# Who copies the gather's index words: VectorE behind the sampling, in place of ScalarE

**Profile.** How to read it: one execution, slowest core, us unless ns; L and a number is a source line. 1 busy time by engine, 2 the same in 40 slices (tenths; PEclk the granted TensorE clock), 3 DMA queues, 4 the chain that set the end, 5 groups by cost and what they waited for, 6 DMA issues and landing times.

```text
span 6149.6 us, 66602 instructions
## 1 busy us (share of the span) xinstructions
PE 4273.1 (69%) x16380; PEld 2666.1 (43%) x16380; DVE 4900.6 (80%) x12981; ACT 959.6 (16%) x2075; POOL 3888.1 (63%) x4115
## 2 busy tenths in 40 slices
PE   4867777777677767776777677767776444469776
PEld 2434444444444444444444444444444333344332
DVE  6888889888898889888988898888888655657554
ACT  1211111111111111111111111111111111100000
POOL 0077777777777777777777777777777777720000
PEclk9988899999899889998988899989898777769999
DMA  7978777788787778877888788777777555549999
GB/s 268 313 252 268 257 260 258 260 268 269 240 276 260 258 256 278 261 259 247 270 268 268 241 271 266 257 260 241 235 232 228 160 160 159 160 169 384 421 421 412
DMA packets 931609, 1612.85 MB, mean 262 GB/s; under 512 B 80944, under 2 KB 605872, under 8 KB 929456
## 3 DMA queue, kind: packets, MB, share of 16 engines
q0 software_dynamic: 196608, 537.13, 26.5%
q10 hardware_dynamic: 595968, 536.90, 25.7%
q1 hardware_dynamic: 138928, 537.74, 25.6%
HBM read 1074.58 MB, written 536.87 MB: 262 GB/s over the span
## 4 chain that ended last, share of the span: by engine, by line
POOL 58%; issue 21%; DVE 6%; ACTq 5%; PE 4%; DMA 4%; POOLq 0%; DVEq 0%; ACT 0%; SPq 0%
POOL patch L913 58%; ACTq L1289 5%; DMA out_dram<-patch 1%; DVE patch L621 1%; DMA xs_mem<-x_dram 1%; DVE bst L437 1%; DVE vring L504 1%; PE psO L1154 1%; PE psT L1154 1%; PE psA L1154 1%; DMA v<-vring 1%; PE psA L1014 0%; DMA patch<-x_dram 0%; DMA patch<-x 0%; DVE psI L634 0%
## 5 line engine op out<-in xcount | busy, mean ns | idle before, releaser
L913 POOL DMA_INDIRECT patch<-v,index_now x4096 | 3882.1, 948 | 1535.0 <-issue 1531.7
L1014 PE MATMUL psA<-wB,xa_mem 128*128 128x364 f32 x3824 | 1529.9, 546 | 731.0 <-DVE taps L516 722.7
L621 DVE TENSOR_TENSOR patch<-patch,psI 128x384 f32<-128x384 f32 x2048 | 1038.0, 548 | 570.6 <-DMA patch<-v,index_now 540.5
L1014 PEld LDWEIGHTS psA<-wB,xa_mem 128*128 128x128 f32 x3824 | 793.7, 220 | 1344.4 <-DVE taps L516 923.7
L1046 PE MATMUL psO<-sampT,wO_sb 128*128 128x512 f32 x2048 | 969.1, 618 | 0.0
L1074 PE MATMUL psG<-x1T 128*128 128x129 f32 x4096 | 626.7, 317 | 439.3 <-DVE gram L657 438.3
L1074 PEld LDWEIGHTS psG<-x1T 128*128 128x128 f32 x4096 | 587.0, 228 | 466.8 <-issue 242.9
L1173 ACT ACTIVATE vring<-vring 128x512 f32<-128x512 f32 x512 | 320.3, 626 | 2416.1 <-DVE vring L504 2416.1
L1060 PE MATMUL psT<-ident,xr_mem 128*128 128x128 f32 x2048 | 314.6, 304 | 390.4 <-DVE xr_mem L648 389.5
L1046 PEld LDWEIGHTS psO<-sampT,wO_sb 128*128 128x128 f32 x2048 | 392.0, 202 | 396.5 <-issue 396.3
L1060 PEld LDWEIGHTS psT<-ident,xr_mem 128*128 128x128 f32 x2048 | 266.3, 159 | 506.7 <-issue 417.6
(11 more groups left out here) (215 smaller groups left out, 2953.2 us busy)
## 6 DMA issues: line engine op xcount, KB each, us to landing
v<-vring ACTq DMA_DIRECT2D x128, 2048.0 KB
xa_mem<-x_dram SPq DMA_DIRECT2D x128, 1024.0 KB, 9.5
xr_mem<-x_dram SPq DMA_DIRECT2D x128, 1024.0 KB, 6.2
x<-xr_mem ACTq DMA_DIRECT2D x128, 1024.0 KB
xs_mem<-x_dram SPq DMA_DIRECT2D x112, 1024.0 KB, 6.6
patch<-v,index_now POOLq DMA_INDIRECT x4096, 3.8
patch<-x SPq DMA_DIRECT2D x64, 1024.0 KB, 13.7
out_dram<-patch ACTq DMA_DIRECT2D x64, 1024.0 KB, 32.5
```

The lines of the kernel that those rows point to most:

```text
L621: eng.tensor_tensor(two, two, w4[:, 2 * v:2 * v + 2, 0:3].unsqueeze(3).to_broadcast([P, 2, 3, CG]), ALU.mult)
L913: eng.indirect_dma_start(out=patch[n][:, t, :], out_offset=None, in_=v2_flat[k], in_offset=bass.IndirectOffsetOnAxis(ap=index_now[n][:, t: ...
L1014: mm = eng.matmul(conv_bank[wide][r][:, 0:NA], xa[m][j][:, c, r * W:(r + 1) * W], wB[:, c, :], start=(c == 0), stop=(c == CC - 1))
```

**Old kernel.**

| | before |
|---|---|
| time, median of 3 | 6152.73 us |
| profiled execution: its time, its span | 6151.32 us, 6149.6 us |
| PE (matmul) busy | 4273.1 us, 69% |
| VectorE (DVE) busy | 4900.6 us, 80% |
| ScalarE (ACT) busy | 959.6 us, 16% |
| GpSimd (POOL) busy | 3888.1 us, 63% |
| chain that ended last, by engine | POOL 58%, issue 21%, DVE 6% |
| granted clock of TensorE, mean | 0.883 |

**Computes.**

```python
def _L0_conv_ref(x, offset_w, offset_b, mod_w, mod_b, kv_w, kv_b, out_w, out_b):
    offsets = conv2d(x, offset_w, offset_b, 1)
    mod = 1.0 + jnp.tanh(conv2d(x, mod_w, mod_b, 1))
    kv = conv2d(x, kv_w, kv_b, 0)
    v = kv[:, C:].reshape(B, HEADS, HD, H, W)
    ...
    px = xx + off[:, :, 0]
    py = yy + off[:, :, 1]
    gx = 2.0 * px / (W - 1) - 1.0
    gy = 2.0 * py / (H - 1) - 1.0
    grid = jnp.stack([gx, gy], axis=-1)
    sampled = _sample(v, grid) * mod[:, g_idx][:, :, None]
    out = sampled.reshape(B, C, H, W)
    return conv2d(out, out_w, out_b, 0)
...
x = x + _L0_conv_ref(_gn(x), ...)
x = x + _L1_conv_ref(_gn(x), L1_conv_weight, L1_conv_bias)
```

**Modification.** ScalarE's `indices` goes away, with the semaphore `placed`. VectorE copies the same 16 index words behind `sample(g, i, m, q, j, 1)`, two pairs ahead; for the last two pairs of an image they are the first of the next image. For the first image that is sampled, VectorE makes its four copies behind the whole loop over pairs of the stage before. GpSimd's `gather` waits for the copy alone, no longer for `sampled` as well.

```diff
--- before.py
+++ after.py
@@ -166,7 +166,6 @@
             sem("place_" + n) for n in ("a", "ix", "low", "high", "corner", "far", "slope", "tent", "hat", "mod", "wy", "w"))
         mod_in = sem("mod_in")
         mod_out = sem("mod_out")
-        placed = sem("placed")
         index_cp = sem("index_cp")
         got = [[sem(f"got{n}{h}") for h in range(2)] for n in range(RING)]
         added = [[[[sem(f"added{j}{h}{u}{k}") for k in range(2)] for u in range(2)] for h in range(2)]
@@ -596,7 +595,6 @@
                                                wy2[:, :, :, :], ALU.mult)
                 stored.then_inc(place_w, 1)
                 eng.wait_ge(place_w, turn)
-                eng.sem_inc(placed, 1)
 
             def weights_in(i):
 
@@ -640,6 +638,11 @@
                     eng.tensor_tensor(half[:, t:t + NH // 2, :], part[:, :, 0, :], total, ALU.add)\
                        .then_inc((taken[j][h], sampled[j][h])[u], 1)
 
+            def indices(b, i, m, j):
+
+                eng.tensor_copy(index_now[2 * m + j][:, :], index[:, bass.ds((i * 2 + j) * NJ, NJ)])\
+                   .then_inc(index_cp, 1)
+
             def residual(b, i, m, q, j):
 
                 eng.wait_ge(xr_ld[m], (b * (PAIRS // 2) + q) * 16 + 16)
@@ -683,6 +686,10 @@
                             conv_out(ca, ci, cm, cq, j, (0, 1), g is None)
                         if g is not None:
                             sample(g, i, m, q, j, 1)
+                            if not (isinstance(i, int) and i >= PAIRS - 2):
+                                indices(g, i + 2, m, j)
+                            elif a is not None:
+                                indices(a, i + 2 - PAIRS, m, j)
                         if s is not None and first:
                             take_stats(s, j, 0)
                             take_stats(s, j, 1)
@@ -712,6 +719,10 @@
                                 sum_taps(a, i, m, s is not None)
 
                 pairs(eng, pair)
+                if g is None:
+                    for i in range(2):
+                        for j in range(2):
+                            indices(a, i, i, j)
                 if a is None and s is None:
                     residual(g, PAIRS - 1, 1, PAIRS // 2 - 1, 0)
                     gram_add(g, PAIRS - 2)
@@ -902,7 +913,6 @@
             def gather(b, k, i, m, j):
 
                 n = 2 * m + j
-                eng.wait_ge(sampled[j][1], b * PAIRS + i + 1)
                 eng.wait_ge(index_cp, (b * PAIRS + i) * 2 + j + 1)
                 alone(eng)
                 for t in range(NJ):
@@ -1209,14 +1219,6 @@
                                    psT[h][:, :].rearrange("p (q n) -> p q n", n=P), ACT.Copy)\
                        .then_inc(psT_free[h], 1)
 
-            def indices(b, i, m, j):
-
-                n = 2 * m + j
-                eng.wait_ge(sampled[j][1], b * PAIRS + i + 1)
-                eng.wait_ge(placed, b * NQ + i + 1)
-                eng.activation(index_now[n][:, :], index[:, bass.ds((i * 2 + j) * NJ, NJ)], ACT.Copy)\
-                   .then_inc(index_cp, 1)
-
             def modulation(b, q):
                 eng.wait_ge(mod_in, b * NQ + q + 1)
                 eng.activation(pm["th"][:, :, :], pm["tm"][:, :, :], ACT.Tanh).then_inc(mod_out, 1)
@@ -1228,11 +1230,6 @@
                     ca, ci, cm, cq = conv_of(a, s, i, m, q)
                     prepare = last and ca is not None
                     for j in range(2):
-                        if not last:
-                            if g is not None:
-                                indices(g, i + 1, 1 - m, j)
-                        elif a is not None:
-                            indices(a, 0, 0, j)
                         if ca is not None and not (prepare and j == 0):
                             dup(ca, ci, cm, j, (0, 1))
                         one, three = ago(1, p, g, i, m, q, j), ago(3, p, g, i, m, q, j)
```

**After the run.** The kernel needs nearly the same time, 0.17% more.

| | before | after |
|---|---|---|
| time, median of 40 runs each | 6148.91 us (6140.64 to 6154.28) | 6159.41 us (6152.0 to 6165.13) |
| ratio | | 1.0017, 95% interval 1.0013 to 1.0022 |
| span of the profiled execution | 6149.6 us | 6158.5 us |
| VectorE busy, instructions | 4900.6 us, 12981 | 4919.5 us, 13237 |
| ScalarE busy, instructions | 959.6 us, 2075 | 933.1 us, 1819 |

What follows compares the result with a forecast made beforehand. The prediction took GpSimd's 4096 indirect gathers to bound the kernel. A first gather 11.6 us later, with no slack behind it and about nothing back from the dropped wait, gave 6152.7 + 11.6 = 6164.3 us, range 6158 to 6169.

Steps and rivals of the forecast that it cites:

- the gathers follow one another from first to last with hardly a wait in between: GpSimd's 4096 gathers: 5128.59 us from first to last, 1.252 us each, with no real wait for index copies or buffers.
- The 306 us that the prediction had left over: Of 1535 us idle ahead of gathers, the part beside gaps of about 1,229: hardly more than the time before the first gather.
- earlier index words for later blocks are worth nothing: Gathers after the first: bringing the index words of later blocks sooner was claimed to be worth almost nothing.
- VectorE has room for the copies: VectorE: 256 more copies at about 0.25 us, 64 us in all, fit into its 540.5 us of waits for gathers.
- The start: First gather: waits for copies behind VectorE's pair 15, starts near 308.4 instead of 296.81, and all 11.6 us reach the end.
- the term that was set at 0.4 us: Between VectorE's copy of weights, ending at 308.04, and the first gather: a first index copy and GpSimd's wake-up, about 0.4 us.
- The time itself, 6164.3 us: Whole changed kernel: 6152.7 + 11.6 = 6164.3 us, 0.19% slower; chances 0.04 faster, 0.53 within 0.2%, 0.43 slower.
- The strongest way to the other side: GpSimd's dropped second wait: gives back 5 us, with as much again from gathers starting without it; about 6154 us, not slower.

**Why the prediction was right.**

The changed kernel is 10.5 us slower, 6159.41 us against 6148.91 (ratio 1.0017, interval 1.0013 to 1.0022), because the first of its 4096 gathers starts later and nothing behind it has slack. The gather waits for its index words, and VectorE copies these only behind the 16th and last pair of blocks (pair 15) of image 0's convolution, while the kernel before had to wait only for the last store of image 0's values, which lands some 15 us after its issue (14.57 in that trace). Put in numbers: from the issue of that store to the first gather it took 15.92 us before and 28.78 after, 12.9 more; from the first gather to the last it took 5128.59 and 5128.53. With the first four copies moved ahead of VectorE's pair 15, and the other 252 left on VectorE, the kernel took 6146.24 us, ratio 0.9999 (0.999 to 1.0008). With all copies on ScalarE, as before, and only the first two moved to the end of ScalarE's pair 15, it took 6160.63 us, ratio 1.002 (1.0011 to 1.0029). The place of the first copies does it, whichever engine makes them.

Point by point:

- That the gathers follow one another from first to last with hardly a wait in between, so that they bound the kernel, held. The 306 us that the prediction had left over, beside its gaps of 0.30, were called hardly more than the time before the first gather; that time is 287.64 us, and the other 18 are mostly rounding: 1535.0 less 287.64, over 4095 gaps, is 0.305 each. In the changed kernel the idle time ahead of gathers splits into 295.9 us of waits for index copies, nearly all of it before the first gather, and 4094 gaps of 0.30 us. The step from gather to gather was read from starts, 5128.59 / 4095 = 1.252 us. The Trainium skill ("Perfetto Trace Analysis", GPSIMD Engine Instruction) advises just that, start-to-start spacing in place of reported spans, for GpSimd. That 0.948 of work and 0.305 of gap add up to the same step is no test of it, since the gap is what the reported span leaves of the step; no run shows whether the spans would mislead.
- That earlier index words for later blocks are worth nothing held: first to last gather moved by 0.06 us.
- That VectorE has room for the copies held, and by more than was needed. With three further copies of the same 16 words behind every sampling, 768 in all, the kernel took 6157.82 us, ratio 1.0016 (1.0007 to 1.0025), while VectorE's wait for gathers fell from 545.8 to 484.1 us. In the changed kernel itself the copies are 58.4 us busy where 64 were put down.
- That the copies don't hinder GpSimd had not been argued, and could have been the loss. The Trainium skill ("SBUF — State Buffer", SBUF: two separate sides) warns that a VectorE fp32 copy within SBUF can lock GpSimd out of writing descriptors for as long as it runs. With 1024 copies of 16 words in the kernel the gathers took 5130.0 us from first to last, against 5128.5 with 256 and 5129.6 in a kernel with none on VectorE. If each of the 768 had held GpSimd for its 168 ns (the median), it would have been 129 us more (an estimate); 1.5 us were seen. For uint32 copies this small the traces show no such stall; which mode of VectorE they ran in, and what larger or fp32 copies do, no run shows.
- The start was mis-sized a little, in the term that was set at 0.4 us without a row behind it: one index copy and GpSimd's wake-up. From the end of the copy of weights (303.76) to the first gather (304.79) it took 1.03 us. The gather waits for the first index copy alone, which starts at 303.67 and has a median of 0.168 us, so that some 0.95 us are the wake-up. That makes the shift 12.3 us where 11.6 was forecast: 308.04 + 1.03 - 296.81 = 12.26. The other 0.6 of the measured 12.9 is that VectorE ended its pair 15 27.75 us behind the issue of the store in the changed kernel's trace and 27.15 before.
- The time itself, 6164.3 us, was forecast 4.9 too high, and the measured 6159.41 lies near the lower end of the range, 6158 to 6169. Of the 4.9 us, 3.8 are the start of the sum: the median of 3 runs before was 6152.7 us, that of 40 is 6148.91. The forecast difference of 11.6 us lies within the measured 8.0 to 13.5, as does 12.3; why the median difference is 10.5 and not 12.3 is left open, since its interval doesn't tell them apart. Three further kernels with a late first copy came out 10.5 us (with the three further copies), 13.0 us (with GpSimd's second wait put back) and 13.3 us (with the copies on ScalarE) above the kernel before that ran beside them.
- The strongest way to the other side, that dropping GpSimd's second wait gives back about 5 us, fell: with that wait put back the kernel took 6160.34 us, ratio 1.0017 (1.0008 to 1.0026), and the gathers took 5128.8 us from first to last, 0.3 more than without it.

A reader who had only the two traces could take the first gathers, 296.81 and 304.79, and name a delay of 8.0 us. The changed kernel's trace had by chance reached its last store 4.9 us sooner. Measured from that store the delay is 12.9.

**What to carry to other kernels.**

Where one engine never waits between its first instruction and its last, as GpSimd in its 4096 gathers here, and the change leaves its own work alone, what counts is when it starts and what comes behind its end: look for what a change puts in front of the first one, and above all at the copy of the moved step that serves the opening, since that need not be at the same place in the new engine's stream as in the old. In an engine that waits for the bottleneck hundreds of us in total, a few small instructions more can be free: here 65 us of copies went into 546 us of waits. Mark the distance from the event that used to release the first start, not from zero, since the time up to there differs from run to run.

**What the runs showed of the hardware.**

GpSimd started some 0.95 us behind the end of the VectorE copy that it waited for (303.67 + 0.17 to 304.79), about as long behind a ScalarE copy (305.77 + 0.20 to 306.92), and 1.28 us behind the landing of a store by the chain in one trace (273.70 + 14.60 to 289.58), 1.35 in another (280.89 + 14.57 to 296.81). That is more than the 0.30 us between two gathers, and is paid once. Four queued copies of 16 words took VectorE 0.40 us together, though each has a median of 168 ns. The time up to the last store of image 0's values, 273.70 to 282.48 us over six profiles, spreads nearly as wide as the effect that was looked for.
